# Attention of a four-block kernel: float32r parts in two row halves of TensorE, paired maxima, a shift row by DMA, a later division

**Trace summary.** How to read it: one execution, slowest core, us unless ns; L and a number is a source line. 1 busy time by engine, 2 the same in 40 slices (tenths; PEclk the granted TensorE clock), 3 DMA queues, 4 the chain that set the end, 5 groups by cost and what they waited for, 6 DMA issues and landing times. The chain is left out here.

```text
span 3879.9 us, 59438 instructions
## 1 busy us (share of the span) xinstructions
PE 3476.7 (90%) x20372; PEld 2069.6 (53%) x20373; DVE 2412.8 (62%) x3819; ACT 1634.1 (42%) x2048; POOL 534.0 (14%) x555
## 2 busy tenths in 40 slices
PE   6899999999999999978985999999999971699975
PEld 3233323232323233325654999999999971366644
DVE  5799989898989899926785444444444422244436
ACT  4266666666666666653231222222222220122210
POOL 0010000000000000011210111111111104200016
PEclk9699999999999999989997999999999985799987
DMA  3330000000000000020000000000000024111113
GB/s 120 108 104 19 17 18 17 18 17 18 17 18 17 18 17 17 1 82 0 0 0 23 1 0 0 0 0 0 0 0 0 0 84 162 56 46 46 44 50 115
DMA packets 81345, 123.47 MB, mean 32 GB/s; under 512 B 13936, under 2 KB 62576, under 8 KB 80768
## 3 DMA queue, kind: packets, MB, share of 16 engines
q1 hardware_dynamic: 71552, 94.82, 7.8%
q0 software_dynamic: 9600, 26.23, 2.0%
HBM read 76.95 MB, written 44.04 MB: 31 GB/s over the span
## 5 line engine op out<-in xcount | busy, mean ns | idle before, releaser
L491 DVE TENSOR_REDUCE top<-scores 128x1 f32<-128x512 f32 x2048 | 1318.8, 688 | 156.3 <-PE scores L550 154.1
L474 ACT ACTIVATE probs<-scoresT 128x1024 f32<-128x1024 f32 x1024 | 992.9, 1021 | 474.7 <-PE scoresT L561 471.9
L550 PE MATMUL scores<-kst,qst 96*128 96x512 bf16 x2048 | 728.9, 393 | 35.0 <-DMA kst<-k_parts 17.8
L561 PE MATMUL scoresT<-qst,kst 112*128 112x512 bf16 x2048 | 615.8, 382 | 14.5 <-issue 13.5
L576 PE MATMUL outT<-probs,vstage 128*32 128x512 f32 x4096 | 549.4, 609 | 0.7 <-ACT probs L474 0.7
L550 PEld LDWEIGHTS scores<-kst,qst 96*128 96x128 bf16 x2048 | 198.9, 97 | 633.8 <-DVE top L491 410.7
L561 PEld LDWEIGHTS scoresT<-qst,kst 112*128 112x128 bf16 x2048 | 199.4, 99 | 218.8 <-ACT probs L474 22.9
L414 POOL TENSOR_TENSOR qst<-mostT,delta 16x2048 bf16<-16x2048 bf16 x32 | 129.9, 4061 | 1129.9 <-ACT mostT L452 1129.9
L576 PEld LDWEIGHTS outT<-probs,vstage 128*32 128x32 f32 x4096 | 80.8, 108 | 213.5 <-issue 210.6
L1121 DVE COPY attn<-B 128x1024 f32<-128x1024 f32 x32 | 39.2, 1224 | 208.5 <-PE B L1246 208.5
L1668 DVE TENSOR_TENSOR m_h<-m_first,e_b 128x512 f32<-128x512 f32 x72 | 49.8, 692 | 181.1 <-PE m_first L1715 181.1
(11 more groups left out here) (281 smaller groups left out, 5259.5 us busy)
## 6 DMA issues: line engine op xcount, KB each, us to landing
qst<-q_parts SPq DMA_DIRECT2D x192, 64.0 KB, 2.2
kst<-k_parts SPq DMA_DIRECT2D x192, 64.0 KB, 2.2
e_w<-in_L_ffn_W SPq DMA_DIRECT2D x3, 4096.0 KB, 26.5
sorted_x<-zeros SPq DMA_DIRECT2D x1, 9216.0 KB, 28.9
m_x<-sorted_x SPq DMA_DIRECT2D x72, 128.0 KB, 2.0
sorted_y<-m_y POOLq DMA_DIRECT2D x72, 128.0 KB, 2.0
q_parts<-parts SPq DMA_DIRECT2D x24, 256.0 KB, 2.4
k_parts<-parts SPq DMA_DIRECT2D x24, 256.0 KB, 3.2
```

What stands on the lines that cost most here:

```text
L474: nc.scalar.activation(probs[:, kt % RING, 1024 * half:1024 * half + 1024], scoresT[:, half], ACT.Exp).then_inc(p_ready, 1)
L491: v.reduce_max(top[:, par, t, quarter:quarter + 1], bank(use + quarter), AX.X).then_inc(m_used, 1)
L550: nc.tensor.matmul(bank(use), qst[0:STACK, j % RING, P * t:P * t + P], kst[0:STACK, j % RING, 512 * quarter:512 * quarter + 512], start=Tr ...
L561: last = nc.tensor.matmul(scoresT[:, half, 512 * q:512 * q + 512], kst[0:STACK + SHIFT, j % RING, P * kt:P * kt + P], qst[0:STACK + SHIFT, ...
```

**Old kernel.**

- median of 3 runs: 3883.06 us (3877.93 to 3890.88)
- profiled execution, span: 3879.9 us
- PE busy, share of the span: 3476.7 us, 90%
- DVE busy: 2412.8 us, 62%
- ACT busy: 1634.1 us, 42%
- POOL busy: 534.0 us, 14%

**Computes.**

```python
def _L0_attn_ref(x, rby, Wq, bq, Wk, bk, Wv, bv, Wo, bo, ln_gamma, ln_beta):
    B, S, d = x.shape                      # 2, 2048, 256; 16 heads of 16
    red, blue, yellow = (rby[0], rby[1], rby[2])
    x = x + _pos_encoding(S, d, yellow)[None, :, :]
    def proj(W, b):
        return (x @ W.T + b).reshape(B, S, N_HEADS, D_K).transpose(0, 2, 1, 3)
    Q, K, V = (proj(Wq, bq), proj(Wk, bk), proj(Wv, bv))
    scale = jnp.sqrt(D_K * (1.0 + TENSION * red))
    logits = jnp.einsum('bhqd,bhkd->bhqk', Q, K) / scale
    scale_matrix = 1.0 + red * 0.1 + blue * 0.05 + yellow * 0.15
    logits = logits * scale_matrix
    attn = jax.nn.softmax(logits, axis=-1)
    out = jnp.einsum('bhqk,bhkd->bhqd', attn, V) * (1.0 + yellow * eps_adaptive)
    out = out.transpose(0, 2, 1, 3).reshape(B, S, d)
    out = out @ Wo.T + bo
    x = x + out
...
    return normalized * gamma_rby + ln_beta
```

**Modification.** Q and K are split into two float32r parts instead of three bfloat16 ones. Three products of parts make 48 stacked rows, and one more row holds the shift. These rows are held twice, in partitions 0 to 48 and 64 to 112: the first copy has the first 1,024 queries, the second the others, and matmuls on the two copies use different row halves of TensorE. The maxima go in 44 operations a pair: 24 over one bank, 20 over two banks at once (128x1024). Two DMA transfers write the shift row, where GpSimd multiplied a 16-row matrix; the copies of the maxima lie 10 operations ahead, and the weighting of values lags two steps. The undivided result and the denominators are stored in DRAM, and the third stage loads them, spreads the reciprocals by matmuls with a constant matrix and multiplies on VectorE; the turns of the result at both ends fall away.

```diff
-PARTS = 3
-STACK = 6 * DK
-SHIFT = TPB
+PARTS = 2
+STACK = 3 * DK
+COPY = 64
+HALF = SEQ // 2
...
-                        nc.scalar.activation(parts[:, g % 2, w, 0], qkf[:, w], ACT.Copy).then_inc(p1, 1)
-                    for w in range(2):
-                        act.wait_ge(r1, 2 * n - 1 + w)
-                        nc.scalar.activation(parts[:, g % 2, w, 1], qkf[:, w], ACT.Copy).then_inc(p2, 1)
+                        nc.scalar.activation(parts[:, g % 2, w, 0], qkf[:, w], ACT.Copy).then_inc(high_ready, 1)
...
-                        dve.wait_ge(p1, 2 * n - 1 + w)
-                        v.tensor_tensor(qkf[:, w], qkf[:, w], parts[:, g % 2, w, 0], ALU.subtract).then_inc(r1, 1)
-                    for w in range(2):
-                        dve.wait_ge(p2, 2 * n - 1 + w)
-                        v.tensor_tensor(parts[:, g % 2, w, 2], qkf[:, w], parts[:, g % 2, w, 1],
-                                        ALU.subtract).then_inc(p3, 1)
+                        dve.wait_ge(high_ready, 2 * n - 1 + w)
+                        v.tensor_tensor(parts[:, g % 2, w, 1], qkf[:, w], parts[:, g % 2, w, 0].bitcast(F32),
+                                        ALU.subtract).then_inc(low_ready, 1)
...
-Q_PARTS, K_PARTS = (0, 0, 0, 1, 1, 2), (0, 1, 2, 0, 1, 0)
+Q_PARTS, K_PARTS = (0, 0, 1), (0, 1, 0)
+
+
+OPS = 44
+SINGLE, FIRST_DOUBLE = 2, 0
+
+
+def max_blocks(k):
+
+    if k in (0, 1):
+        return [(k, 2 - k)]
+    if k >= OPS - 2:
+        return [(k + 20, 2 if k == OPS - 2 else 0)]
+    r = k // 2 - 1
+    if k % 2 == 0:
+        return [(2 + 3 * r, 2)]
+    return [(3 + 3 * r, 0), (4 + 3 * r, 1)]
...
+        LEAD = 10
+        LAG = 2
...
+            def shift(s, j):
+
+                sp.wait_ge(mostT_cast, s + 1)
+                for copy in range(2):
+                    row = COPY * copy + STACK
+                    sp.dma_start(qst[row:row + 1, j, :].rearrange("o (c p) -> o c p", p=P).bitcast(F32),
+                                 mostT[COPY * copy:COPY * copy + 8, :].bitcast(F32)).then_inc(shift_in, 16)
+
+            def store(s, buf):
+
+                sp.wait_ge(o_copied, s + 1)
+                for q in range(QB):
+                    sp.dma_start(io.o_num[ds(DK * s, DK), 512 * q:512 * q + 512], oT[32 * q:32 * q + DK, buf, :]).then_inc(o_stored[buf], 16)
+                sp.dma_start(io.o_den[ds(QB * s, QB), :], oT[DK:P:32, buf, :]).then_inc(o_stored[buf], 16)
...
-            def shift(s, j):
-
-                pool.wait_ge(mostT_cast, s + 1)
-
-                pool.wait_ge(v_staged, s + 1)
-                nc.gpsimd.tensor_tensor(
-                    qst[STACK:STACK + SHIFT, j, :].rearrange("p (t q) -> p t q", q=P),
-                    mostT[:, :].unsqueeze(1).to_broadcast([SHIFT, TPB, P]),
-                    mem.delta[:, :].rearrange("p (t q) -> p t q", q=P), ALU.mult).then_inc(shift_ready, 1)
...
-                for quarter in range(QB):
-                    dve.wait_ge(m_ready, 4 * TPB * s + QB * t + quarter + 1)
-                    v.reduce_max(top[:, par, t, quarter:quarter + 1], bank(use + quarter), AX.X).then_inc(m_used, 1)
+                dve.wait_ge(m_ready, OPS * s + max(k, 1) + 1)
+                blocks = max_blocks(k)
+                i, bank = blocks[0]
+                out = top[:, par].rearrange("p c n g -> p (c n g)")[:, i:i + len(blocks)]
+                if len(blocks) == 1:
+                    v.reduce_max(out, scores[:, bank], AX.X).then_inc(m_used, 1)
+                else:
+                    v.reduce_max(out, scores[:, 0:2], AX.X).then_inc(m_used, 1)
...
-            def normalise(s):
-                dve.wait_ge(oT_ready, s + 1)
-                out = bank(OUT_USE).rearrange("p (c j d) -> p c j d", j=QB, d=32)
-                wait(dve, o_done, s)
-                v.reciprocal(recip[:], out[:, :, :, DK]).then_inc(dve_s, 1)
-                dve.wait_ge(dve_s, 2 * s + 1)
-                v.tensor_scalar(recip[:], recip[:], mem.out_scale[:, 0:1], None, ALU.mult).then_inc(dve_s, 1)
-                dve.wait_ge(dve_s, 2 * s + 2)
-                v.tensor_tensor(mem.attn[:, ds(s, 1), :, :].rearrange("p o (j c) d -> p c (o j) d", c=QB),
-                                out[:, :, :, 0:DK], recip[:, :, :].unsqueeze(3).to_broadcast([P, QB, QB, DK]),
-                                ALU.mult).then_inc(o_done, 1)
...
+                    wait(pe, m_used, OPS * s + k - 1)
+
+            def query_scores(s, r, j, k):
+
+                if k == 1:
                     pe.wait_ge(loaded[j % RING], LOADS * (r + j // RING + 1))
-                free_bank(use, QB * (TPB * s + t) + quarter, turned)
-                nc.tensor.matmul(bank(use), qst[0:STACK, j % RING, P * t:P * t + P],
-                                 kst[0:STACK, j % RING, 512 * quarter:512 * quarter + 512],
-                                 start=True, stop=True).then_inc(m_ready, 1)
+                free_bank(s, k)
+                for i, bank in max_blocks(k):
+                    c, n, copy = i // 8, i % 8 // 2, i % 2
+                    rows = slice(COPY * copy, COPY * copy + STACK)
+                    last = nc.tensor.matmul(scores[:, bank], qst[rows, j % RING, P * c:P * c + P],
+                                            kst[rows, j % RING, 512 * n:512 * n + 512], start=True, stop=True)
+                last.then_inc(m_ready, 1)
...
                 wait(pe, p_ready, 2 * TPB * s + 2 * kt + half - 1)
-                for q in range(2):
-                    last = nc.tensor.matmul(scoresT[:, half, 512 * q:512 * q + 512],
-                                            kst[0:STACK + SHIFT, j % RING, P * kt:P * kt + P],
-                                            qst[0:STACK + SHIFT, j % RING, 1024 * half + 512 * q:1024 * half + 512 * q + 512],
-                                            start=True, stop=True)
+                for copy in range(2):
+                    rows = slice(COPY * copy, COPY * copy + STACK + 1)
+                    last = nc.tensor.matmul(scoresT[:, half, 512 * copy:512 * copy + 512],
+                                            kst[rows, j % RING, P * kt:P * kt + P],
+                                            qst[rows, j % RING, 512 * half:512 * half + 512], start=True, stop=True)
                 last.then_inc(e_ready, 1)
...
+            VALUES = 4
+            UNITS = TPB * (2 + VALUES)
...
+                        for item in ("first", "values", "second"):
+                            if item == "first":
+                                key_scores(s, j, kt, 0)
+                                units += 1
+                            elif item == "second":
+                                key_scores(s, j, kt, 1)
+                                units += 1
+                            else:
+                                if kt >= LAG:
+                                    weigh_values(s, j, kt - LAG)
+                                elif not is_first(r, j):
+                                    weigh_values(s - 1, j - 1, TPB + kt - LAG)
+                                units += VALUES
+                            while done < units * OPS // UNITS:
+                                more, q = 1 + (done + LEAD) // OPS, (done + LEAD) % OPS
+                                if not is_last(r, j + more, PAIRS + (q < 2)):
+                                    max_step(s + more, r, j + more, q)
+                                done += 1
...
+            def heads(g):
+
+                dve.wait_ge(spread_ready, g + 1)
+                v.tensor_tensor(aT[:, ds(g, 1)].rearrange("p o k t -> p (o k) t"), aT[:, ds(g, 1)].rearrange("p o k t -> p (o k) t"),
+                                mixed[:], ALU.mult).then_inc(heads_ready, 1)
...
+            def spread(g):
+
+                pe.wait_ge(inverted, g // QB + 1)
+                for k in range(KD):
+                    last = nc.tensor.matmul(mixed[:, k], select[:, g % QB, k], denom[:, g // QB], start=True, stop=True)
+                last.then_inc(spread_ready, 1)
```

More of the change, by code:

```diff
@@ L111, in embed_and_project @@
         q_out, k_out, v_out = sem("a_q_out"), sem("a_k_out"), sem("a_v_out")
-        p1, r1, p2, p3 = (sem(f"a_{n}") for n in ("p1", "r1", "p2", "p3"))
+        high_ready, low_ready = sem("a_high"), sem("a_low")
         stored = [sem(f"a_stored{j}") for j in range(2)]
@@ L138, in store @@
                     b, slot = pair // 2, (2 * pair + g) % GT
[L140 to L145, removed]
+                    sp.wait_ge(low_ready, 4 * pair + 2 * g + 2)
+                    for s in range(PARTS):
+                        for w, dst in ((0, io.q_parts[s, g, ds(b, 1), :, ds(512 * (pair % 2), 512)]),
+                                       (1, io.k_parts[s, ds(b, 1), :, ds(512 * slot, 512)])):
+                            sp.dma_start(dst.rearrange("o (m p) t -> p (o m) t", p=P).bitcast(F32),
+                                         parts[:, g, w, s, :, :].bitcast(F32)).then_inc(stored[g], 16)
             run_rounds(sp, store, GROUPS // 2)
```

(173 more changed lines are left out.)

143 lines of the change are left out of this document (54 added, 89 removed).

**Outcome.** The edit cost 2.4% of the run time.

The kernel became slower: 3974.76 us (3957.38 to 3999.88, 4 runs) against 3883.92 us, a ratio of 1.0239 (1.0194 to 1.0284). The profiled execution took 3962.41 us and has a span of 3960.7 us, 80.8 us more than before.

| stretch | before, us | after, us | difference |
|---|---|---|---|
| start to the first query-major matmul | 146.1 | 148.9 | +2.8 |
| to the first copy of a pair's result (ACT oT) | 97.9 | 113.5 | +15.6 |
| to the copy of the 32nd result | 1461.9 | 1512.9 | +51.0 |
| to the network's first matmul | 37.1 | 58.0 | +20.9 |
| to the first matmul of linear attention | 351.9 | 342.3 | -9.6 |

The account below looks back on a forecast made before the run. TensorE and VectorE were taken to bound the attention loop, at 41 to 42.5 us a pair plus about 1 us of waits: 43.3 us, 90 us less over 32 pairs. Net about 80 us off gave 3790 us, range 3690 to 3900.

Parts of the forecast that it names:

- the 43.3 that were forecast: Attention loop: time per pair in us, from engine needs of 41 to 42.5 plus waits; 2.8 us less than before.
- Waits of one on the other add about 1 us: Attention loop: TensorE and VectorE waiting for each other add about 1 us a pair to their work.
- both engines need 41 to 42.5 us a pair: Attention loop: VectorE needs 41.0 us a pair for reductions, TensorE 42.4 us for matmuls and bursts on the values.
- the forecast's 41.0 us: VectorE's maxima per pair: 24 reductions of 688 ns (16.5 us) plus 20 of 1,024 elements at 1224 ns (24.5 us).
- The price of a float32r matmul, 394 ns with nothing beside it: TensorE in the attention loop: a 512-column matmul costs 48.8/124 = 394 ns, weight load included; 128 of them a pair.
- the case named as the strongest way to a slower kernel: Attention loop: halves don't overlap in float32r, 67.6 us a pair, about 4570 us; slower by any way had chance 0.22.
- The 25.2 us for overlapping halves: TensorE's float32r matmuls per pair: 64 x 0.394 us if both row halves work at the same time.
- the two row halves work at the same time in float32r: TensorE in the attention loop: assumed overlap of the halves, giving 25.2 us of matmuls and 42.4 us in all a pair.
- The clock, named as a lesser risk: TensorE's clock might fall, as to 0.50 in the first pair's maxima when it waited for VectorE; no size or own chance given.
- The third stage: After the attention loop: starts 10 to 15 us later, by the heads' round trip through DRAM and loads ahead of Wo.
- The projection: Before the attention loop: the split of Q and K loses a few us at the projection's end.
- The other case, some 170 us off: Attention loop: the halves also hide one another's weight loads, VectorE alone is the limit, some 170 us off; no own chance.

Follow-up runs that it names:

- the one-bank kernel: Changed kernel with its 20 two-bank reductions undone, 64 reductions of one bank each and a lead of 15 operations: 4516.77 us (4433.06 to 4641.91, 4 runs).

**Why the prediction was wrong.**

The forecast was 3790 us, within 3690 to 3900; the kernel took 3974.76.

The main cause: the order of the work in TensorE's queue. In each of a pair's 16 key-major steps, the new schedule puts 1.83 of the step's 2.75 maxima operations right behind the burst of matmuls on the values, where they catch up at once; the next operation then finds its banks still under reduction by VectorE, and the key-major scores that ScalarE needs, or the next burst, stand behind it. With the operations spread evenly, one constant changed, the same kernel takes 3822.06 us instead of 3974.76, 1.6% less than the kernel before instead of 2.4% more, and a pair of batch and head 43.9 us instead of 47.65. That time lies in the forecast's range, and the pair is 0.6 us above the 43.3 that were forecast. From the copy of the first result to that of the 32nd, 1378.5 us pass instead of 1512.9.

- **"Waits of one on the other add about 1 us" is the step that failed.** TensorE stood idle for 7.2 us a pair, 5.4 behind banks that VectorE had not freed and 1.4 behind a late copy of the last pair's result. The sum took the larger of two busy times, as if the engines ran freely beside each other. With three banks, two of them often in one operation, TensorE is one operation ahead at most, and its queue is in order. A pair took 1.2 us more than before instead of 2.8 less.
- **That both engines need 41 to 42.5 us a pair** held as an upper bound: TensorE is busy for 40.4 us and VectorE for 39.2. But both terms were added up from lengths of records, which overlap. On VectorE the forecast's 41.0 us looked like a gain over 64 x 0.688 = 44.0; by the row from before it was busy with reductions for 1318.8/32 = 41.2 us only, and with the pairing undone it was busy for 40.0 us a pair, 0.8 more than with it.
- **The price of a float32r matmul, 394 ns with nothing beside it, was misread.** It is the length of a record. The other two products of the same sum run between the 124 of that row, and they start 0.23 us apart (kernel before):

```profile
2136.62 0.40 PE L1240 MATMUL C<-wv_low,hT_high 128*128 128x512 f32 x1
2136.62 0.19 PEld L1241 LDWEIGHTS C<-wv_high,hT_low 128*128 128x128 f32 x1
2136.85 0.39 PE L1241 MATMUL C<-wv_high,hT_low 128*128 128x512 f32 x1
...
2137.08 0.40 PE L1239 MATMUL C<-wv_high,hT_high 128*128 128x512 f32 x1
```

  So the case named as the strongest way to a slower kernel, 67.6 us a pair and 4570 us if the halves don't overlap, was priced far too high: 128 x 0.23 + 17.2 are 46.6 us, about what a pair took before. The 25.2 us for overlapping halves, 64 x 0.394, rest on the same reading; by the starts named in the next point they are 64 x 0.33 = 21.1 us, so that TensorE's term stayed an upper bound by luck.
- **That the two row halves work at the same time in float32r** held. In the timeline of the changed kernel two matmuls on the two halves start at 351.20, two more at 351.54, and the burst behind them at 351.87: 0.33 us for two, where one behind the other would need 0.46. With VectorE's work cut to an eighth of the elements a pair took 39.95 us, less than the 46.6 of one behind the other. The Trainium skill, "TensorE: Matmul & The Clock Gate", Part 3 (packing small matmuls), says that a weight load overlaps a running matmul only when its row group differs. The traces do not bear out the "only": the load at 2136.62 above starts with the matmul at 2136.62, which uses the same 128 rows.
- **Spreading evenly gave back 3.75 us a pair, copying the last pair's result one exponential earlier 1.5, both together 3.8.** So the 1.4 us behind the copy are no cost of its own: they lie in a gap that the uneven spread leaves open. Undoing the paired maxima, with the uneven spread kept, made a pair longer (49.35 us at full clock), so the pairing alone is not the fault.
- **The clock, named as a lesser risk, took part.** The forecast took its fall in the first pair's maxima for a sign that TensorE waited for VectorE; the row has TensorE busy for 47.46 and VectorE for 47.32 of 48.90 us and doesn't show it, though the weight loads of that stretch did wait 37.6 us for VectorE in the trace. In the changed kernel's profiled execution the clock fell behind a turn of the loop and stayed at 0.50 for 64.9 us; the two pairs there took 66.5 and 50.0 us, 21 us more than two others. Windows of the changed kernel (from and to, length, PE, PEld, DVE, ACT and POOL busy with instructions in brackets, then the clock, DMA share and GB/s):

```profile
200.00:225.00 25.00, 22.51 (x81) 8.66 (x80) 17.03 (x19) 10.93 (x11) 0.00 (x0) 0.50 1.01 360
225.00:250.00 25.00, 22.21 (x143) 8.71 (x135) 19.90 (x25) 16.10 (x17) 0.00 (x0) 0.96 0.00 1
...
1000.00:1025.00 25.00, 24.48 (x93) 8.14 (x86) 12.76 (x14) 10.43 (x11) 0.00 (x0) 0.50 0.02 6
1025.00:1050.00 25.00, 24.05 (x93) 8.57 (x93) 14.31 (x18) 11.12 (x12) 0.00 (x0) 0.50 0.00 1
...
1075.00:1100.00 25.00, 21.99 (x144) 8.51 (x140) 21.22 (x25) 16.94 (x18) 0.00 (x0) 1.00 0.00 1
```

  In the first pair's steps it was at half as well, to about 227 us (198 before the change). Of the 15.6 us lost up to the first copy of a result, 10.0 lie in these steps and 5.6 in the maxima ahead of them; how much of that is the clock was not isolated. In the loop of the profiled executions with the earlier copy or the even spread no spell was longer than 17.1 us. That gaps on TensorE bring the long spells on fits these traces but was only argued; what holds one for 65 us was not isolated.
- **The third stage**, whose later start was put at 10 to 15 us, cost 20.9 us at its start and gave 9.6 back later: 11.3 net. The turns of the heads, which are gone from every group, fit the 9.6; this was not tried alone. At its start (timeline after):

```profile
1775.28 0.60 ACT L477 ACTIVATE oT<-outT 128x512 f32<-128x512 f32 x1 [1.18 <-PE outT L597]
...
1795.05 3.35 DVE L844 RECIPROCAL c_denom<-c_denom 64x512 f32<-64x512 f32 x1 [60.50 <-DMA attn<-o_num]
...
1810.00 5.75 PE L886 MATMUL mixed<-wo,attn 128*128 128x256 f32 x16 [2.17 <-DVE attn L807]
```

  19.8 us pass between the copy of the last result and the start of the first reciprocal, by way of DRAM, and each reciprocal of 64 x 512 takes 3.35 us.
- **The projection**, forecast to be a few us shorter by the lighter split of Q and K, gave nothing: the first query-major matmul starts 2.8 us later. TensorE works there without a gap until about 129 us (128 before), so the splitting doesn't set the pace; then it waits for DMA, 19.6 us where it was 17.8.
- **The other case, some 170 us off** if the halves also hid their weight loads, was added up too high: 46.1 - 41.0 us are 163 over 32 pairs, and less by the third stage.

**What to carry to other kernels.**

When two engines are both near the limit, the larger of their busy times is a bound, not a forecast: look at how many buffers lie between them and at what stands behind each wait in the in-order queue. A producer's operations are best spread by the consumer's time, and an operation that may have to wait should not stand ahead of work that a third engine needs. When a change takes work off the busiest engine and the time does not fall, look first for idle time that has appeared on all engines at once. And where records overlap, take the price of an operation from the distance between starts, not from the length of a record.

**What the runs showed of the hardware.**

- A float32r weight load of 128 columns took 194 ns from 49 rows, about as from 128 rows in the products of linear attention (188); the bfloat16 loads of the kernel before took 97 to 99 ns.
- Half clock held on with TensorE busy nearly all the time: in the one-bank kernel the clock was 0.50 over 300 us in which TensorE was busy for 291.9, and a pair took 75.05 us against 49.35 at full clock.
- Float32r matmuls of 512 columns on 128 rows, each with a weight load of its own, start 0.23 us apart in the kernel before, though a record is 394 ns long; on two row halves, pairs of them start 0.33 us apart in the changed kernel (351.20 and 351.54).
- A record of a reduction of 128 x 1,024 into two maxima is 1221 ns long and one of 128 x 512 is 685, but records that follow one another overlap: with 20 pairings VectorE was busy for 39.2 us a pair of batch and head, without them for 40.0, so a pairing saved 0.04 us.
- A reciprocal of 64 x 512 took 3.35 us, where a multiplication by a scalar of the same shape took 0.48.
